# One ring of three PSUM pairs for the maxima and the exponentials of a causal attention

## The diff under test

From the first step with exponentials on, the three pairs form one ring: maxima take `pA`, `pC`, `pB` in phases 0, 1, 2 and exponentials take `pB`, `pA`, `pC`, so the order is A, B, C, A, B, C. The instruction for the exponentials covers both heads at once in every step, after both copies of the hidden tiles in phase 2. TensorE's waits follow: a maxima phase waits for the exponentials that last held its pair, and an exponential phase waits for the maxima that last held its pair.

```diff
@@ -232,7 +232,13 @@
 
         def max_pair(k, p):
 
+            if k >= LAG:
+                return (pA, pC, pB)[p]
             return (pA, pC if k >= UNITS else pB)[(3 * k + p) % 2]
+
+        def probs_pair(p):
+
+            return (pB, pA, pC)[p]
 
         PHASES = ((0, 512), (512, 1024), (1024, 1280))
 
@@ -640,9 +646,9 @@
                 if a == 0:
                     if t >= 2:
                         act.wait_ge(s("down_ps"), t - 1)
-                    act.activation(hqT[:, t % 2, 0:2, :].rearrange("p k t -> p (k t)"), pB[:, 0, 256:512], ACT.Copy)
+                    act.activation(hqT[:, t % 2, 0:2, :].rearrange("p k t -> p (k t)"), probs_pair(2)[:, 0, 256:512], ACT.Copy)
                 else:
-                    act.activation(hqT[0:96, t % 2, 2, :], pB[0:96, 1, 256:384], ACT.Copy).then_inc(s("hqT_done"), 1)
+                    act.activation(hqT[0:96, t % 2, 2, :], probs_pair(2)[0:96, 1, 256:384], ACT.Copy).then_inc(s("hqT_done"), 1)
 
             def exponentials_causal(e):
 
@@ -651,15 +657,10 @@
                     act.wait_ge(s("pv_ps"), (e - PT_SLOTS) // 2 + 1)
                 t = e + LAG - TILE_AT
                 for p, (lo, hi) in enumerate(PHASES):
-                    if e >= TAIL:
-                        act.wait_ge(s("e_ps"), 6 * e + 2 * p + 2)
-                        src = (pB, pA, pC)[p][:, :, 0:hi - lo]
-                        act.activation(slot[:, :, lo:hi], src, ACT.Exp).then_inc(s("e_done"), 2)
-                    for a in range(2) if e < TAIL else ():
-                        act.wait_ge(s("e_ps"), 6 * e + 2 * p + a + 1)
-                        if p == 2 and 0 <= t < TILES:
-                            hidden_copied(t, a)
-                        act.activation(slot[:, a, lo:hi], pB[:, a, 0:hi - lo], ACT.Exp).then_inc(s("e_done"), 1)
+                    act.wait_ge(s("e_ps"), 6 * e + 2 * p + 2)
+                    for a in range(2) if p == 2 and 0 <= t < TILES else ():
+                        hidden_copied(t, a)
+                    act.activation(slot[:, :, lo:hi], probs_pair(p)[:, :, 0:hi - lo], ACT.Exp).then_inc(s("e_done"), 2)
                     if p < 2:
                         yield p
 
@@ -1392,7 +1393,7 @@
 
                 b, r = divmod(e, 8)
                 h = slice(64 * a, 64 * a + 64)
-                bank = ((pB, pA, pC)[p] if e >= TAIL else pB)[:, a, :]
+                bank = probs_pair(p)[:, a, :]
                 t = e + LAG - TILE_AT
                 if p == 2 and 0 <= t < TILES:
 
@@ -1499,23 +1500,24 @@
                         p = u // 2
                         if k == UNITS and p == 0:
                             pe.wait_ge(s("up_mul"), TILES)
-                        if 3 * k + p >= 2:
-                            pe.wait_ge(s("m_done"), 4 * k + (-1, 0, 1)[p])
-                        if p == 1 and 0 <= k - TILE_AT - 2 < TILES:
-                            pe.wait_ge(s("down_added"), k - TILE_AT - 1)
+                        if k <= LAG and 3 * k + p >= 2 and not (k == LAG and p == 2):
+                            pe.wait_ge(s("m_done"), 4 * k + (-1, 0, 1)[p] if k < LAG else 4 * k)
+                        if e >= 1 or e == 0 and p == 2:
+                            pe.wait_ge(s("e_done"), 6 * e + (-2, 0, 2)[p])
                         query_scores(k, p)
                     if u % 2 == 0:
                         weighted_values(e, u // 2)
                     if probs and u % 2 == 0:
                         p = u // 2
+                        if maxima:
+                            pe.wait_ge(s("m_done"), 4 * k + (0, 1, 3)[p])
+                        else:
+                            if e == TAIL:
+                                pe.wait_ge(s("m_done"), 4 * PAIRS1)
+                            pe.wait_ge(s("e_done"), 6 * e - 4 + 2 * p)
+                        if p == 0 and 0 <= k - TILE_AT - 2 < TILES:
+                            pe.wait_ge(s("down_added"), k - TILE_AT - 1)
                         for a in range(2):
-                            if e > TAIL:
-                                pe.wait_ge(s("e_done"), 6 * e + 2 * p - 4)
-                            elif e == TAIL:
-                                pe.wait_ge(s("e_done"), 6 * e)
-                                pe.wait_ge(s("m_done"), 4 * PAIRS1)
-                            elif 6 * e + 2 * p + a >= 2:
-                                pe.wait_ge(s("e_done"), 6 * e + 2 * p + a - 1)
                             key_scores(e, p, a)
                     if u == 2:
                         normalised_values(k)
```

## What the kernel has to compute

```python
def _L1_attn_ref(x, q_proj_weight, k_proj_weight, v_proj_weight, o_proj_weight):
    num_heads = 16
    B, S, d_in = x.shape
...
    scores = jnp.einsum('bhtc,bhkc->bhtk', q, k) * scale
    causal = jnp.tril(jnp.ones((S, S), dtype=bool))
    scores = jnp.where(causal, scores, -jnp.inf)
    attn = jax.nn.softmax(scores, axis=-1)
    out = jnp.einsum('bhtk,bhkc->bhtc', attn, v)
    out = out.transpose(0, 2, 1, 3).reshape(B, S, d_k)
    return jnp.einsum('bsv,dv->bsd', out, o_proj_weight)
```

## The kernel as it stood

| what | value |
|---|---|
| median of 3 runs | 752.4 us (751.57 to 760.14) |
| profiled execution's own time | 757.74 us |
| its span | 756.0 us |
| PE busy | 648.7 us (86%) |
| DVE busy | 558.3 us (74%) |
| ACT busy | 441.6 us (58%) |
| POOL busy | 329.5 us (44%) |
| exponentials of L662, one head each | 132 instructions, from 573.5 to 703.3 us |

### One profiled run, no edit

How to read it: one execution, slowest core, us unless ns; L and a number is a source line. 1 busy time by engine, 2 the same in 40 slices (tenths; PEclk the granted TensorE clock), 3 DMA queues, 4 the chain that set the end, 5 groups by cost and what they waited for, 6 DMA issues and landing times.

```text
span 756.0 us, 12294 instructions
## 1 busy us (share of the span) xinstructions
PE 648.7 (86%) x4633; PEld 371.6 (49%) x4633; DVE 558.3 (74%) x880; ACT 441.6 (58%) x719; POOL 329.5 (44%) x272
## 2 busy tenths in 40 slices
PE   3549999997799958999997889865988999999785
PEld 2126666766444536667766545433432444444232
DVE  5898999997355469999997247785899889857211
ACT  3838899997212258999997213343224556556673
POOL 5444666663003066666663132522004666542341
PEclk9968999999999989999999989996995899999898
DMA  6500000000000000000000000143200000000000
GB/s 183 145 0 2 1 1 1 2 1 1 1 1 0 0 2 1 1 2 2 1 2 1 2 0 1 42 127 93 75 0 4 1 3 2 1 4 2 32 15 15
DMA packets 17190, 14.51 MB, mean 19 GB/s; under 512 B 6210, under 2 KB 15212, under 8 KB 17132
## 3 DMA queue, kind: packets, MB, share of 16 engines
q1 hardware_dynamic: 17132, 13.73, 6.4%
HBM read 6.19 MB, written 1.05 MB: 10 GB/s over the span
## 4 chain that ended last, share of the span: by engine, by line
PE 42%; DVE 6%; issue 5%; ACT 3%; POOL 3%; SPq 1%; DMA 1%; ACTq 0%; POOLq 0%; DVEq 0%
PE pE L1427 5%; PE pB L1407 3%; PE pC L1281 3%; PE pB L1237 2%; PE pE L1320 2%; PE pA L1383 2%; PE pC L1202 1%; PE pA L1213 1%; PE pE L1206 1%; PE pA L1387 1%; SPq L323 1%; PE pB L1291 1%; PE pE L1262 1%; PE pA L1305 1%; PE pA L1306 1%
## 5 line engine op out<-in xcount | busy, mean ns | idle before, releaser
L372 POOL TENSOR_TENSOR arena<-arena 128x512 f32<-128x512 f32 x64 | 85.3, 1354 | 116.8 <-ACT arena L585 63.1
L381 POOL TENSOR_TENSOR rn<-ss,mhalf 128x16 f32<-128x16 f32 x32 | 104.8, 3275 | 14.5 <-DVE ss L869 11.5
L662 ACT ACTIVATE arena<-pB 128x512 f32<-128x512 f32 x132 | 64.2, 525 | 36.5 <-PE pB L1407 36.3
L446 POOL TENSOR_SCALAR_AFFINE_SELECT arena<-arena 128x256 f32<-128x256 f32 (+1 forms) x96 | 45.8, 502 | 81.4 <-ACT arena L662 57.5
L1281 PEld LDWEIGHTS pC<-arena 128*128 128x128 f32 x512 | 60.5, 193 | 17.2 <-ACT arena L545 17.1
L1281 PE MATMUL pC<-arena 128*128 128x128 f32 x512 | 65.9, 282 | 2.7 <-ACT arena L545 2.6
L1237 PE MATMUL pB<-identf,arena 128*128 128x128 f32 x256 | 37.6, 293 | 25.3 <-DVE arena L905 24.5
L1427 PE MATMUL pE<-arena 128*9 128x256 f32 (+2 forms) x640 | 50.5, 394 | 8.5 <-POOL arena L446 4.6
L1014 DVE TENSOR_REDUCE nm<-pA 128x2 f32<-128x1024 f32 (+1 forms) x64 | 51.0, 817 | 7.2 <-PE pA L1387 6.9
L541 ACT ACTIVATE arena<-pB 64x512 f32<-64x512 f32 x64 | 37.9, 592 | 31.0 <-PE pB L1237 30.5
L522 ACT ACTIVATE arena<-pC,b1e_sb 128x512 f32<-128x512 f32 (+1 forms) x24 | 16.4, 683 | 60.0 <-PE pC L1202 60.0
(11 more groups left out here) (238 smaller groups left out, 1517.4 us busy)
## 6 DMA issues: line engine op xcount, KB each, us to landing
arena<-arena SPq DMA_DIRECT2D x48, 128.0 KB, 2.4
arena<-wqkv SPq DMA_DIRECT2D x2, 768.0 KB, 5.2
x_tok<-x SPq DMA_DIRECT2D x4, 256.0 KB, 3.9
out<-lru_out SPq DMA_DIRECT2D x4, 256.0 KB, 2.3
arena<-w SPq DMA_DIRECT2D x2, 341.0 KB
rope_sb<-rope SPq DMA_DIRECT2D x1, 512.0 KB, 5.1
arena<-wo SPq DMA_DIRECT2D x2, 256.0 KB
arena<-nmT SPq DMA_DIRECT2D x24, 8.0 KB
```

Of the source, the lines that this page charges most:

```text
L372: pool.tensor_tensor(ropeA[:, v].rearrange("p (h d) -> p h d", h=HEADS), raw[:, g % 2, v].rearrange("p (h d) -> p h d", h=HEADS), table[:, ...
L381: pool.tensor_tensor(rn[:, g % 2, :], ss[:, g % 2, :], mhalf[:, :], ALU.pow).then_inc(s("rn_done"), 1)
L446: pool.affine_select(v, v, [[0, v.shape[1]], [1, P]], ALU.is_ge, zero, base=0, channel_multiplier=-1).then_inc(s("e_masked"), 1)
L662: act.activation(slot[:, a, lo:hi], pB[:, a, 0:hi - lo], ACT.Exp).then_inc(s("e_done"), 1)
```

## On the chip

The kernel now needs 0.75% more time.

The changed kernel took 763.78 us (median of 12 runs, 762.22 to 765.44). The kernel before took 758.95 us over 12 runs, among them the three whose median of 752.4 us stands above. The ratio is 1.0075, with a 95% interval of 1.0054 to 1.0097; the two medians alone give 1.0064.

A forecast was written before the change was run, and what follows sets the result against it. The prediction took TensorE to bound the kernel where the change acts. It summed 7 - 5 - 1 to a gain of 1 us, forecasting 751 us with a range of 744 to 760.

The forecast's parts named there:

- TensorE bounds the stage, so only its waits count: Between 600 and 680 us TensorE is busy 39.00 and 38.55 of 40 us, so the change can only shorten its waits.
- 7 us of TensorE's waits on ScalarE come back: Weight loads waited 13.6 us for exponentials before next-phase scores entered the same bank; half, 7 us, counted as gain.
- 5 us for maxima phases that wait for late phase 2 exponentials: Phase 1 maxima wait 0.6 us for the previous phase 2 exponentials; charged in half of 16 hidden-tile steps, 5 us.
- 1 us for exponential phases that wait for maxima: Exponential phases wait for the previous maxima; VectorE is near full only until about 640 us, so 1 us is charged.

## Review

### Why the prediction was wrong

The forecast was a gain of 1 us from 752.4 us, in a range of 744 to 760 us. The kernel took 763.78 us. Of the 12.8 us between the two, about 6.5 are no effect of the change: the forecast started from three runs of the kernel before, and over twelve runs that kernel took 758.95 us. Against that median the change made the kernel slower by 4.8 us.

The main cause is the joint exponential of phase 2, one instruction for both heads. It runs behind both hidden copies and so ends 0.4 us later (1.06 us after the last scores instead of 0.67). GpSimd's mask waits for it, and GpSimd's two quantising passes of 1.68 us, which need nothing of it, stand behind that mask in order. VectorE's next short operation ends only with those passes (0.05 us after the second one), so the steps with these passes lengthen, and TensorE, which waits for VectorE and for later work in GpSimd's queue, stands idle in turn. With phase 2 alone put back to one head at a time, the kernel took 759.57 us, level with the 759.61 us of the kernel before timed with it: a ratio of 1.0012 (0.9996 to 1.0028) in place of 1.0075. With the joint exponential kept, and only GpSimd's passes issued ahead of the mask, it took 759.45 us, a ratio of 1.0004. Part of what that returned is a gain of the new order by itself, as two of the steps with these passes became shorter than in the kernel before (5.99 against 6.30 us and 6.25 against 7.07 us).

- *TensorE bounds the stage, so only its waits count.* This step failed. TensorE was busy 39.0 of 40 us, but the change added waits of TensorE on VectorE, which was busy 36.55 us, and VectorE in turn was held by GpSimd. Between 600 and 640 us TensorE's busy time fell to 36.90, because it waited for VectorE (1.24 and 0.55 us) and for GpSimd (1.30 us). GpSimd, busy 27.26 of 40 us, was not in the sum at all.
- *7 us of TensorE's waits on ScalarE come back.* This step failed too. The weight loads' waits fell from 13.6 to 6.1 us, but there were not 7 us to gain: in the kernel before TensorE was idle in only 3.7 of the 130 us in which these exponentials run, and no matmul stood idle for an exponential. The old waits lay behind matmuls that were still streaming. With the first step and phase 2 both put back as before, where only the ring of three pairs and the joint exponentials in phases 0 and 1 remain, the kernel took 757.37 us, a ratio of 0.998 (0.9961 to 1.0): a gain of at most about 3 us, and perhaps none. In its trace the 22 steps before the last one with maxima took 0.85 us longer than in the kernel before, and what follows took 1.7 us less.
- *5 us for maxima phases that wait for late phase 2 exponentials.* The lateness was about right (0.4 us for a forecast 0.6), the engine that pays was wrong. In the changed kernel the matmuls of that phase stood idle for an exponential once, for 0.4 us. The payer was GpSimd's queue, and behind it VectorE. The prediction worked out the late end and did not follow it to all its readers.
- *1 us for exponential phases that wait for maxima.* Somewhat low: with these waits alone added to the kernel before, these 22 steps grew by 1.36 us in all, and the kernel took 761.67 us, a ratio of 1.0023 (1.0007 to 1.0039), about 2 us. They also make the wait on VectorE (0.75 us in that run, absent before) that GpSimd's delay then lengthens to 1.24 us.
- *Not foreseen: the start.* The first maxima phase of the ring waited for one VectorE maximum more than its pair needs, and that step grew by 0.77 us. With that wait and the one-head exponentials of the first step alone put back, the kernel took 761.49 us, a ratio of 1.0022 (1.0006 to 1.0039): 1.9 us slower than with phase 2 put back, but about half of the loss, or more, gone as well. How it gave back more than the 0.77 us is not shown; in its trace that came in steps at another clock.
- *Not foreseen: the clock.* Twice, soon after TensorE had idled (for 1.24 us and for 1.30 us), its granted clock stood at 0.50 (1.2 GHz) where the kernel before had 1.00. The step with the first of these stretches took 7.76 us. With the first step put back it took 6.25 us at full clock, although the same wait of 1.24 us was still there, so such a wait is not followed by a fall every time. With phase 2 put back it took 6.26 us.

In the 22 steps before the last one with maxima, which lost 5.98 us, putting back phase 2 returned 4.57 us and putting back the first step 3.31 us. The two sum to more than was lost, because both return the 1.5 us of the step in which the clock first fell. How much of the loss is clock alone was not separated. That step lost 1.5 us to it, by the traces of the two kernels that differ only in the first step (7.76 against 6.25 us).

### What to carry to other kernels

Joining instructions on an engine with time to spare is not free: it moves the end of the last one, and every reader of that result, and all that stands behind that reader in its in-order queue, moves with it. So list the readers on all engines, not only the one that looks like the bottleneck. When a result must come late, first look for work in the reader's queue that does not need it and issue that ahead; here one moved call gave back the whole loss, though it also gained something of its own.

### What the runs showed of the hardware

One VectorE operation on 44 columns took from 0.18 us (kernel before) to 1.39 us (changed kernel). In the steps shown it ended 0.04 to 0.05 us after a GpSimd pass that it overlapped, as these rows of the timeline of the changed kernel show:

```profile
602.19 1.68 POOL L362 TENSOR_TENSOR arena<-arena 128x704 f32<-128x704 f32 x1
...
603.95 1.68 POOL L364 TENSOR_TENSOR arena<-arena 128x704 f32<-128x704 f32 x1
...
604.28 1.39 DVE L763 TENSOR_SCALAR qsc<-qam 128x44 f32<-128x44 f32 x1
```

The operation ends at 605.67 us and the pass at 605.63 us. The Trainium skill ("SBUF — State Buffer", section "Who interferes with whom") says that VectorE in a two-port mode, which `tensor_scalar` can enter, and GpSimd take turns on one pair of ports, each for a whole instruction. These ends agree with it; which mode this operation was in, no run here shows.

The position of ScalarE's table load was not foreseen either. The same load of 1.28 us ran ahead of the wait for the first scores when the first exponential took one head (from 566.39 us in the kernel before), and behind it when it took both (from 576.53 us in the changed kernel).
